# Four GNN layers on 8 cores: the row term of layer 2's attention by TensorE transposes, leaky relu in one ScalarE function, small vector work moved, all orders and PSUM banks anew

### Which function is being tuned?

```python
def _layernorm(x, axis=-1, eps=1e-05):
    m = jnp.mean(x, axis=axis, keepdims=True)
    v = jnp.var(x, axis=axis, keepdims=True)
    return (x - m) / jnp.sqrt(v + eps)
...
    def _L1_gnn_ref(x, adj, W1, b1, gamma, beta, W2, b2):
...
            H = (adj != 0).astype(x.dtype)
            w = adj.reshape(N, -1)[:, :C]
            xw = jnp.einsum('ncd,hd->nch', x, W)
            Dn = jnp.einsum('nce,ne->nc', H, w)
            Dn = jnp.where(Dn > 0, 1.0 / Dn, 0.0)
            Be = H.sum(axis=1)
            Be = jnp.where(Be > 0, 1.0 / Be, 0.0)
            m = Be[:, :, None] * jnp.einsum('nce,nch->neh', H, xw)
            out = Dn[:, :, None] * jnp.einsum('nce,neh->nch', H, m)
            return out + b
...
    def _L2_gnn_ref(X, A, Wv, bv, aw, ab, Wk, bk):
        Xw = X @ Wv + bv
        sj = Xw @ aw[:d, 0]
        si = Xw @ aw[d:, 0]
        e = jax.nn.leaky_relu(sj[:, None, :] + si[:, :, None] + ab[0], negative_slope=0.2)
        alpha_matrix = A * jnp.exp(e)
        transition = alpha_matrix / (jnp.sum(alpha_matrix, axis=-1, keepdims=True) + 1e-12)
        H = jnp.zeros(X.shape[:-1] + (d,), dtype=X.dtype)
        Xk = X
        for k in range(Wk.shape[0]):
            H = H + Xk @ Wk[k] + bk[k]
            Xk = jnp.einsum('bij,bjd->bid', transition, Xk)
        return jax.nn.relu(H)
...
    x = _layernorm(x + _L0_gnn_ref(...), axis=-1)
    x = _layernorm(x + _L1_gnn_ref(...), axis=-1)
    x = _layernorm(x + _L2_gnn_ref(...), axis=-1)
    x = _layernorm(x + _L3_gnn_ref(...), axis=-1)
```

### Which lines change?

- si's row: per graph, one TensorE transpose of the column of y0, read as a 128 x 128 matrix by a stride of zero, in place of the hi and lo split, the diagonals and two matmuls.
- Leaky relu: one ScalarE function (Prelu, slope 0.2) with sj as bias for each graph, then one Exp for both graphs, in place of four Exp and a maximum on VectorE. The vector sj times 0.2 is no longer made.
- var + eps of every layer norm: on GpSimd, just before the power, in place of VectorE.
- inc_b: one VectorE instruction for both graphs in place of two. Its last column, `edge_w`, is copied by ScalarE in place of VectorE.
- Every row of `PLAN` and of `BANK` has new numbers. There are 21 warm-ups in place of 57: 10 in place of 22 ahead of the first product of layer 0, 4 in place of 21 in the stretch of the first pairs behind it, 7 in place of 14 at the last pair. The load of the layer-0 weights (`once_w_0`) is the second on its queue instead of the fifth.

```diff
--- before.py
+++ after.py
...
-    "adj_loaded": [72, 120, 349, 1828, 1957, 3083, 3778, 3821],
-    "xt_loaded": [168, 541, 847, 1661, 1785, 2954, 3253, 3649],
-    "once_w_0": [397],
+    "once_ones_r": [0],
+    "xt_loaded": [70, 238, 681, 981, 2216, 3713, 4730, 6378],
+    "once_w_0": [112],
+    "adj_loaded": [154, 280, 639, 1149, 1470, 2079, 2132, 2605],
...
     "warm_up": [
-        6, 50, 94, 138, 182, 226, 270, 314, 358, 402, 446, 490, 592, 614, 636, 658, 680, 724, 768, 812, 856,
-        878, 1091, 1115, 1138, 1161, 1184, 1566, 1589, 1613, 2113, 2280, 2302, 2307, 2308, 2309, 2312, 2749,
-        2772, 2796, 2819, 2842, 22588, 22611, 22713, 22854, 22877, 22900, 22923, 23617, 23640, 23721, 24450,
-        24473, 24496, 24519, 24542],
+        0, 23, 46, 69, 92, 115, 138, 161, 184, 207, 1859, 1882, 2141, 2164, 22987, 23010, 23033, 23056, 23079,
+        23102, 23125],
...
-         "rows": 2, "attn": 2, "mv0": 2, "mv1": 2, "mv2": 2, "mv3": 2, "z3_hi": 2, "z3_lo": 2}
+         "rows": 2, "attn": 2, "rstd0": 2, "rstd1": 2, "rstd2": 2, "rstd3": 2, "z3_hi": 2, "z3_lo": 2}
...
-        minus_half, eps = sb("minus_half", [P, G]), sb("eps", [P, G])
+        minus_half, eps, eps4 = sb("minus_half", [P, G]), sb("eps", [P, G]), sb("eps4", [P, G])
...
-        si_hi, si_lo = sb("si_hi", [P, G], F32R), sb("si_lo", [P, G])
-        diag_hi, diag_lo = sb("diag_hi", [P, G, P], F32R), sb("diag_lo", [P, G, P], F32R)
...
-        sj, sj5 = sb("sj", [P, G]), sb("sj5", [P, G])
-        e_pos, e_neg = late2[:, 2, :, 0:P], late2[:, 2, :, P:]
+        sj = sb("sj", [P, G])
+        e_arg = late2[:, 2, :, 0:P]
...
             def rstd_of(k, n, p):
-                wait(pool, f"mv{k}_1", n)
+                wait(pool, f"mv{k}", n)
+                pool.tensor_tensor(var_eps[k][:, :], mean_var[k][:, :, 1], (eps4 if k == 1 else eps)[:, :], ALU.add) \
+                    .then_inc(sem(f"rstd{k}"), 1)
+                wait(pool, f"rstd{k}_0", n)
                 wait(pool, f"x{k + 1}_1", p)
                 pool.tensor_tensor(rstd[k][:, :], var_eps[k][:, :], minus_half[:, :], ALU.pow) \
                     .then_inc(sem(f"rstd{k}"), 1)
...
-            def si_diag_step(n, p):
-                wait(pool, "si_col", n)
-                wait(pool, "si", p)
-                units = ident[:, :].unsqueeze(1).to_broadcast([P, G, P])
-                pool.tensor_tensor(diag_hi[:, :, :], units, value(si_hi[:, :]).unsqueeze(2).to_broadcast([P, G, P]),
-                                   ALU.mult)
-                pool.tensor_tensor(diag_lo[:, :, :], units, si_lo[:, :].unsqueeze(2).to_broadcast([P, G, P]),
-                                   ALU.mult).then_inc(sem("si_diag"), 1)
...
-            def e_both_step(n, p):
+            def e_pre_step(n, p):
                 if p == 0:
                     act.wait_ge(sem("wk12_lo"), 1)
                     act.wait_ge(sem("wk0_lo"), 1)
+                wait(act, "e_exp", p)
                 wait(act, "si", n)
-                wait(act, "e_exp", p)
-                wait(act, "sj5", n)
-                for g in range(G):
-                    si = ps("si", p)[:, g * P:(g + 1) * P]
-                    act.activation(e_pos[:, g, :], si, ACT.Exp, bias=sj[:, g:g + 1])
-                    last = act.activation(e_neg[:, g, :], si, ACT.Exp, bias=sj5[:, g:g + 1], scale=0.2)
-                last.then_inc(sem("e_both"), 1)
+                wait(act, "sj", n)
+                for g in range(G):
+                    last = act.activation(e_arg[:, g, :], ps("si", p)[:, g * P:(g + 1) * P], ACT.Prelu,
+                                          bias=sj[:, g:g + 1], alpha=0.2)
+                last.then_inc(sem("e_pre"), 1)
+            def e_exp_step(n, p):
+                wait(act, "e_pre", n)
+                wait(act, "alpha", p)
+                act.activation(e_exp[:, :, :], e_arg[:, :, :], ACT.Exp).then_inc(sem("e_exp"), 1)
+            def edge_w_step(n, p):
+                wait(act, f"adj{p % 2}_loaded", p // 2 + 1, 16)
+                wait(act, "prop", p)
+                act.activation(inc_b[:, :, P:P + 1], adjT[p][:, :, 0:1], ACT.Copy).then_inc(sem("edge_w"), 1)
...
-            def var_of(k, n, p):
-                wait(dve, f"mv{k}_0", n)
-                wait(dve, f"rstd{k}", p)
-                dve.tensor_scalar(var_eps[k][:, :], mean_var[k][:, :, 1], LN_EPS / 4 if k == 1 else LN_EPS, None,
-                                  ALU.add).then_inc(sem(f"mv{k}"), 1)
...
-            def edge_w_step(n, p):
-                if p == 0:
-                    dve.wait_ge(sem("consts"), 3)
-                wait(dve, f"adj{p % 2}_loaded", p // 2 + 1, 16)
-                wait(dve, "prop", p)
-                dve.tensor_tensor(inc_b[:, :, P:P + 1], adjT[p][:, :, 0:1], ones[:, 0:G].unsqueeze(2), ALU.mult) \
-                    .then_inc(sem("edge_w"), 1)
...
-            def si_hi_step(n, p):
-                wait(dve, "y0_read_1", n)
-                wait(dve, "si_diag", p)
-                dve.tensor_tensor(si_hi[:, :], y0[:, :, D + 1], ones[:, 0:G], ALU.mult).then_inc(sem("si_hi"), 1)
...
-            def si_col_step(n, p):
-                wait(dve, "si_hi", n)
-                wait(dve, "si_diag", p)
-                dve.tensor_tensor(si_lo[:, :], y0[:, :, D + 1], value(si_hi[:, :]), ALU.subtract) \
-                    .then_inc(sem("si_col"), 1)
...
-            def sj5_step(n, p):
+            def sj_step(n, p):
                 if p == 0:
                     dve.wait_ge(sem("e_const"), 1)
                 wait(dve, "y0_read_1", n)
-                wait(dve, "e_both", p)
-                dve.tensor_scalar(sj[:, :], y0[:, :, D], e_const[:, 0:1], None, ALU.add)
-                dve.tensor_scalar(sj5[:, :], y0[:, :, D], e_const[:, 0:1], 0.2, ALU.add, ALU.mult) \
-                    .then_inc(sem("sj5"), 1)
+                wait(dve, "e_pre", p)
+                dve.tensor_scalar(sj[:, :], y0[:, :, D], e_const[:, 0:1], None, ALU.add).then_inc(sem("sj"), 1)
...
             def inc_b_step(n, p):
                 wait(dve, "edge_1", n)
                 wait(dve, "prop", p)
-                for g in range(G):
-                    last = dve.tensor_scalar(inc_b[:, g, 0:P], inc[:, g, :], edge_r[:, g:g + 1], None, ALU.mult)
-                last.then_inc(sem("inc_b"), 1)
+                dve.tensor_tensor(inc_b[:, :, 0:P], inc[:, :, :], edge_r[:, :].unsqueeze(2).to_broadcast([P, G, P]),
+                                  ALU.mult).then_inc(sem("inc_b"), 1)
...
-            def e_exp_step(n, p):
-                wait(dve, "e_both", n)
-                wait(dve, "alpha", p)
-                dve.tensor_tensor(e_exp[:, :, :], e_pos[:, :, :], e_neg[:, :, :], ALU.max).then_inc(sem("e_exp"), 1)
...
             def si_step(n, p):
-                if p == 0:
-                    pe.wait_ge(sem("ones_r"), 1)
-                wait(pe, "si_diag", n)
                 claim("si", n)
-                pe.matmul(ps("si", p)[:, 0:G * P], ones_r[:, :], diag_hi[:, :, :].rearrange("p g n -> p (g n)"),
-                          start=True, stop=False)
-                pe.matmul(ps("si", p)[:, 0:G * P], ones_r[:, :], diag_lo[:, :, :].rearrange("p g n -> p (g n)"),
-                          start=False, stop=True).then_inc(sem("si"), 1)
+                for g in range(G):
+                    wait(pe, f"y0_read_{g}", n)
+                    last = pe.transpose(ps("si", p)[:, g * P:(g + 1) * P],
+                                        y0[:, g, D + 1:D + 2].to_broadcast([P, P]), ident[:, :])
+                last.then_inc(sem("si"), 1)
```

More of the change, by code:

```diff
@@ L64 @@
     "y12_1": "y12_read_1",
-    "si": "e_both",
+    "si": "e_pre",
     "y1_0": "y1_read_0",
@@ L96 @@
[L96 to L117, removed]
@@ L139 @@
[L139 to L159, removed]
@@ L216 @@
-    "y12_1": [6725, 8197, 12127, 13485, 16363, 18654, 21021, 22442],
-    "y12_read_1": [6884, 8357, 12286, 13928, 16552, 19040, 21180, 22681],
-    "e_exp": [6899, 8366, 12323, 15244, 17151, 18806, 21178, 22560],
-    "alpha": [6944, 8414, 12416, 15290, 17218, 18985, 21244, 22605],
[5 rows of a table removed]
-    "once_hbqk": [7524],
[9 rows of a table removed]
-    "xgT": [9098, 10293, 14087, 16662, 18970, 20977, 22804, 23672],
-    "xg_hi": [9161, 10356, 14446, 16753, 19090, 21040, 22867, 23735],
-    "xg_lo": [9240, 10458, 14521, 16817, 19377, 21103, 22938, 23798],
@@ L264 @@
-    "once_end_0": [24674],
-    "once_end_1": [24875],
-    "once_end_rstd_0": [24891],
-    "once_end_rstd_1": [25130],
-    "once_end_shift_0": [25138],
-    "once_end_x_0": [25162],
-    "once_end_shift_1": [25196],
-    "once_end_x_1": [25220],
-    "once_end_store_0": [25224],
-    "once_end_store_1": [25282],
+    "once_ones_r": [0],
+    "once_ident0": [66],
+    "xt_loaded": [70, 238, 681, 981, 2216, 3713, 4730, 6378],
+    "once_w_0": [112],
+    "adj_loaded": [154, 280, 639, 1149, 1470, 2079, 2132, 2605],
@@ new lines @@
+    "once_v_0": [196],
+    "once_w_1": [322],
```

(175 more changed lines are left out.)

58 lines of the change are left out of this document (removed), and 195 rows, old and new, of tables (BANK, PLAN).

### What does the profiler show before the change?

The page is one execution under the profiler, slowest core; times in us unless marked ns, Lnnn a source line. Parts: engine busy times, 40 slices in busy tenths (PEclk is TensorE's granted clock), DMA queues, the critical chain, the costliest instruction groups (busy, mean ns, idle before and its releaser), DMA issues.

```text
span 260.8 us, 5602 instructions; the slowest of 8 cores (259.5 to 260.8 us)
## 1 busy us (share of the span) xinstructions
PE 245.6 (94%) x1927; PEld 210.6 (81%) x1927; DVE 218.0 (84%) x658; ACT 157.7 (60%) x326; POOL 124.4 (48%) x156
## 2 busy tenths in 40 slices
PE   6899999989999999999999999999999999999970
PEld 5678987878978898899789988988888988867750
DVE  2467689999789978999999879988998995997854
ACT  2266656657658547865685675597456755656641
POOL 1265483831840635474603456176265668462541
PEclk9999999999999999999999999999999999999997
DMA  6999457100100200002003000000300100101011
GB/s 105 269 243 268 146 113 209 45 1 4 41 3 0 63 0 3 1 3 62 0 3 101 4 0 3 0 3 1 82 3 0 41 3 1 40 4 40 21 54 45
DMA packets 9885, 13.20 MB, mean 51 GB/s; under 512 B 769, under 2 KB 7938, under 8 KB 9602
## 3 DMA queue, kind: packets, MB, share of 16 engines
q1 hardware_dynamic: 9858, 12.86, 17.8%
HBM read 10.76 MB, written 2.10 MB: 49 GB/s over the span
## 4 chain that ended last, share of the span: by engine, by line
PE 51%; DVE 21%; issue 11%; POOL 6%; ACT 5%; DMA 3%; POOLq 0%; ACTq 0%; DVEq 0%; SPq 0%
PE psum L1697 29%; PE psum L1709 3%; DMA wts<-in_w 2%; POOL rstd L598 2%; PE psum L1756 2%; DVE stats L1107 2%; PE psum L1901 2%; PE psum L1983 2%; PE psum L1788 2%; DVE att L1124 2%; PE psum L1764 2%; PE psum L2035 2%; DVE zT_lo L1102 1%; DVE hid_stats L1302 1%; DVE inc_b L1472 1%
## 5 line engine op out<-in xcount | busy, mean ns | idle before, releaser
L598 POOL TENSOR_TENSOR rstd<-var_eps,minus_half 128x2 f32<-128x2 f32 x31 | 23.7, 767 | 27.7 <-DVE var_eps L1132 27.3
L1697 PE MATMUL psum<-wk_hi,xT_hi 128*128 128x258 f32 (+1 forms) x64 | 23.5, 367 | 0.0
L1124 DVE TENSOR_TENSOR att<-psum,adjT 128x512 f32<-128x512 f32 x32 | 20.6, 679 | 2.1 <-PE psum L1764 2.1
L786 ACT ACTIVATE x<-res,shift,rstd 128x256 f32<-128x256 f32 x32 | 17.5, 599 | 7.7 <-DVE shift L1138 7.7
L1697 PE MATMUL psum<-wk_hi,xT_lo 128*128 128x258 f32 (+1 forms) x64 | 21.7, 339 | 0.0
L1697 PE MATMUL psum<-wk_lo,xT_hi 128*128 128x258 f32 (+1 forms) x64 | 21.7, 339 | 0.0
L1983 PE MATMUL psum<-ones_r 128*128 128x512 f32 x57 | 18.8, 460 | 2.0 <-DVE ones_r L1526 2.0
L1697 PE MATMUL psum<-w_hi,zT_hi 128*128 128x256 f32 x64 | 18.5, 289 | 0.0
L1697 PE MATMUL psum<-w_hi,zT_lo 128*128 128x256 f32 x64 | 17.9, 279 | 0.0
L1697 PE MATMUL psum<-w_lo,zT_hi 128*128 128x256 f32 x64 | 17.8, 279 | 0.0
L1983 PEld LDWEIGHTS psum<-ones_r 128*128 128x128 f32 x57 | 11.8, 218 | 4.8 <-DVE ones_r L1526 2.0
(11 more groups left out here) (213 smaller groups left out, 886.0 us busy)
## 6 DMA issues: line engine op xcount, KB each, us to landing
xt_in<-in_xt SPq DMA_DIRECT2D x8, 256.0 KB, 5.4
x<-in_x SPq DMA_DIRECT2D x8, 256.0 KB, 3.1
out<-wts SPq DMA_DIRECT2D x7, 256.0 KB, 2.1
vec<-in_v SPq DMA_DIRECT2D x3, 384.0 KB, 7.7
wts<-in_w SPq DMA_DIRECT2D x1, 1028.0 KB, 8.6
wts<-in_w SPq DMA_DIRECT2D x1, 1027.5 KB, 10.9
adjT<-in_adj_t SPq DMA_DIRECT2D x8, 128.0 KB, 4.4
adjN<-in_adj SPq DMA_DIRECT2D x8, 128.0 KB, 4.7
```

Source lines behind the costliest of these rows:

```text
L598: pool.tensor_tensor(rstd[k][:, :], var_eps[k][:, :], minus_half[:, :], ALU.pow) \
L786: act.activation(dst[:, g, :], res[k][:, g, :], ACT.Identity, scale=rstd[k][:, g:g + 1], bias=shift[k][:, g:g + 1]).then_inc(sem(f"x{k + 1 ...
L1124: dve.tensor_tensor(att[p % 2][:, q, :, :, :], ps(f"att_{q}", p).rearrange("p (g c n) -> p g c n", g=G, c=NC), adjT[p][:, :, :].unsqueeze( ...
L1697: last = pe.matmul(dst, a, r, start=b == 0 and j == 0, stop=b == len(lhs) - 1 and j == 2)
```

### How fast was the old version?

| | |
|---|---|
| median of 3 runs | 262.68 us (262.49 to 265.21) |
| the profiled execution, slowest core, span | 260.8 us |
| spans of the 8 cores | 259.5 to 260.8 us |
| mean granted TensorE clock, cores | 0.991 to 0.994 |
| busy: PE / PEld / DVE / ACT / POOL | 245.6 / 210.6 / 218.0 / 157.7 / 124.4 us |
| chain that ended last | PE 51%, DVE 21%, issue 11%, POOL 6%, ACT 5%, DMA 3% |

### What was predicted before the run?

It took TensorE and VectorE to bound the middle in turn; 5 (warm-ups) + 4 (VectorE) + 1 (row) + 1 (weights) less 0.5 us gave 262.7 - 10.5 = 252.2 us, range 247.0 to 258.8.

### Did it help?

Slower: a run takes 0.62% more time than it did.

The changed kernel takes 264.91 us (median of 20 runs, 262.09 to 265.69) where the kernel before takes 262.57 us (median of 20). The ratio is 1.0062, with a 95% interval of 1.0035 to 1.0089: slightly slower. The forecast was 252.2 us. In a few executions the cores of a die show a much lower clock from end to end (one of the kernel before took 291.37 us); the ranges and ratios from here on leave them out.

What follows compares the result with a forecast made beforehand.

Steps and rivals of the forecast that it cites:

- the row term: si's way to alpha, about 2 us shorter per pair, mostly hidden by other pairs; 1 us counted at the last pair.
- The step on GpSimd: Layer norms: GpSimd takes the adds ahead of powers that already wait for it, so the norms get no shorter.
- VectorE's term: VectorE loses some 20 us of 218; at its 21% share of the chain, about 4 us gained.
- an engine's relief is worth its share of the chain: Middle of the kernel: TensorE (51% of the chain) and VectorE (21%) bind in turn, so relief counts by that share.
- The warm-ups' term: TensorE, behind the first product and at the end: 24 warm-ups in a full queue, 0.27 us each, 5 us counted.
- The start: Weights of layer 0 come about 1 us earlier, less 0.5 us for a thinner start.
- its slower case: Two table loads more per pair, or the clock falls where warm-ups are gone: about 273 us; over 1% slower 0.06.

### Why was the prediction wrong?

The forecast was a gain of 10.5 us: 5 from warm-ups that stood in a full TensorE queue, 4 from VectorE's relief, 1 from a shorter way of the row term, 1 from earlier weights, less 0.5 for a start with fewer warm-ups. The kernel lost 2.3 us between the medians, 264.9 us against 262.6 us.

**The main cause of the outcome is a hold that the new order makes.** By a hold is meant that a VectorE instruction lasts until a GpSimd instruction beside it has ended. At 24 us GpSimd starts its 2.4 us subtraction for the lo part of W1 just before VectorE starts the shift of the first pair's layer norm, and the shift takes 2.32 us instead of 0.15. TensorE sits idle for 2.06 us behind it, and on five of the eight cores the granted clock then drops to 0.50, on four for 3.4 us and on the worst for 10 us. With one wait more, so that GpSimd's subtraction starts after the shift, the changed kernel took 261.0 us instead of 264.9. With the hold left in and the idle stretch filled by eight warm-ups it took 262.55 us. So of 3.9 us some 2.4 are the clock and 1.5 the delay. This one hold explains why the kernel got slower, but not the whole miss of 12.7 us: the other 9 us or so are gains that were forecast and did not come. The order put the two steps 8 places of its scale apart (2374 and 2382), which nothing in the diff marks as dangerous.

**The step on GpSimd and the new orders failed.** The prediction said that GpSimd takes over the adds ahead of powers that wait for it anyway, so that the layer norms get no shorter; for longer ones, and for the new orders as such, it had no term. It did not reckon what GpSimd's steps do to VectorE while they run, although the trace of before had it: there the shift already took 155 ns in the median and 745 ns at most. After the change its mean went from 210 to 571 ns, 11.2 us over 31 instructions. VectorE's busy time was to fall by some 20 us and fell by 1.5 us. The 20 us were too many to begin with, as the new operations alone, in the old orders, took off 12.5 us; the other 11 us came back with the new orders, 8.1 of them in the shift (9.6 to 17.7 us). With GpSimd waiting for the shift after most of its powers the mean was 206 ns, VectorE 8.2 us less busy, and the kernel took 258.2 to 260.3 us. That is the best of all that ran, about 2 us below the kernel with the first wait alone. The intervals of the two ratios overlap, so by the metric those 2 us are not settled; but its slowest execution (260.3 us) is below the fastest of the other (260.6 us), and its median core took 255.5 us against 258.1 us.

**VectorE's term (4 us) and the row term (1 us) were mis-sized: together they measured nothing.** With the new operations alone in the old orders VectorE was busy 205.5 us instead of 218.0, and the time stayed (ratio 1.0012, 0.9985 to 1.0039). The step that failed is "an engine's relief is worth its share of the chain". The chain names one engine at each moment, but where two are nearly full the other stands right behind: TensorE's share rose from 51% to 58% as VectorE's fell from 21% to 17%. That was measured with all 57 warm-ups in place; whether the relief is worth more in the changed orders, no run shows.

**The warm-ups' term (5 us) measured 1.7 us.** It took the price of a warm-up (a matmul whose result nobody reads) on the chain, 0.27 us, times 24, and some off. With 24 fewer in the kernel before, which then took 260.6 to 261.2 us, TensorE's busy time did fall by 5.5 us, but 3.7 us came back as idle time. A filler instruction shows up on the chain as if it were work, because it is what the engine did while the thing it would have waited for was under way. (By the lists, the stretch of the first pairs goes from 20 to 4 and the end from 15 to 7, so 16 and 8 go; the description of the change and the prediction have 17 and 7, the sum is the same.)

**The start was better than forecast, its risk was real.** The weights were to come 1 us earlier, less 0.5 us for fewer warm-ups. The first product of layer 0 started at 7.6 us instead of 11.7 on the slowest cores, and 3.3 us earlier in the mean of all eight. But with 10 warm-ups one core of eight, in one of three executions of the kernel with GpSimd's waits, had a clock of 0.50 from 10 to 17 us and was 2 us behind the others. Twelve more there cured the clock and delayed the first product by 2.3 us, and the kernel took 260.4 us. The prediction had the fall of the clock in its slower case, beside a second table load for Prelu; that did not come, the profile after has a single table load, like the one before.

**What the terms leave.** Put together, the measured parts are 1.7 us from warm-ups, nothing from the operations, and the best kernel, the one in which GpSimd waits for the shifts, is 3.9 us below the one before (0.985 of it). The other 2 us or so would belong to the earlier start and the new orders; no run took them apart, and the parts may not simply add. The forecast missed by 12.7 us; 3.9 us for the hold, 5 us for VectorE and the row term and 3.3 us for the warm-ups make 12.2 us of it, with the same reservation.

### What carries over to other kernels?

Before an order is changed, look for small VectorE operations on SBUF that are released by a GpSimd step, and see what GpSimd does next: if it is a long operation, the small one may take as long as it. Price the removal of filler instructions by what their engine would wait for, not by their time on the chain, and the relief of an engine by how near the next one is to full. With eight cores the metric is the slowest, so a short idle stretch that costs the clock only on some cores costs it nearly always (here 28 of the 160 core times of 20 executions had a mean clock below 0.975, but 18 of the 20 executions had at least one of them).
